# A graph-attention kernel: weighted values in a buffer of their own, source indices copied by GpSimd, destination rows in one transfer

## What was changed

Weighted values go to a new buffer `wt` instead of back into `work`; the gathered row is then only keys and values, without the 8 columns ahead of them. A gather waits for the weighing (`s_wv`) of two stages earlier instead of for the sums. GpSimd copies the ten columns of indices of the next stage out of `src_col` itself; the first stage's are still loaded by a transfer. The destination rows of a stage are loaded in one transfer instead of two. Two tables of the chain stages are bf16. `SLOT` is the width of a gathered row and `ROW` (264) that of a weighted one.

```diff
-KAT, VAT = 8, 8 + D
+KAT, VAT = 0, D
...
-             "chain_same": keep("chain_same", [P, T]), "chain_new": keep("chain_new", [H, 2, T]),
+             "chain_same": keep("chain_same", [P, T], BF16), "chain_new": keep("chain_new", [H, 2, T], BF16),
...
+    def columns(self, u):
+        return slice(u * G, (u + 1) * G) if isinstance(u, int) else ds(u * G, G)
...
     def rows_of_nodes(self, sp, u, par):
-        for i in range(2):
-            lo = self.column(u, i, 0)
-            rows = self.tables["local"][lo:lo + PAIRS] if isinstance(u, int) else self.tables["local"][ds(lo, PAIRS)]
-            sp.dma_start(self.drow[i * WIN:(i + 1) * WIN, par], rows[None].to_broadcast([WIN, PAIRS, P])
-                         ).then_inc(self.s_dr[par], 16)
+        rows = self.tables["local"][self.columns(u)].rearrange("(i q) e -> i (q e)", i=2)
+        sp.dma_start(self.drow[:, par].rearrange("p q e -> p (q e)"),
+                     rows[:, None].to_broadcast([2, WIN, PAIRS * P])).then_inc(self.s_dr[par], 16)
...
-        work = sb("work", [P, 2, 2, PAIRS, SLOT])
+        work, wt = sb("work", [P, 2, 2, PAIRS, SLOT]), sb("weighed", [P, 2, 2, PAIRS, ROW])
...
+        s_taken = sem("taken")
...
         def all_slots(par):
-            return work[:, par].rearrange("e i p x -> e (i p) x")
+            return wt[:, par].rearrange("e i p x -> e (i p) x")
...
             def load_next(u, par):
-                loads.index(sp, u + 1, 1 - par)
                 loads.rows_of_nodes(sp, u + 1, 1 - par)
...
             def stage(u, par, half2, has_a, has_c):      # GpSimd
                 if not has_a:
                     return
-                wait_alone(pool, s_index[par], half2 * 16 + 16, s_ppassed)
+                if isinstance(u, int) and u == 0:
+                    wait_alone(pool, s_index[0], 16, s_ppassed)
+                else:
+                    wait_alone(pool, s_taken, u, s_ppassed)
                 for p in range(PAIRS):
                     if not early(u, 2):
 
-                        wait_alone(pool, s_sum, u * PAIRS + (p + 1 - 2 * PAIRS), s_ppassed)
+                        wait_alone(pool, s_wv, u * PAIRS + (p + 1 - 2 * PAIRS), s_ppassed)
                     for i in range(2):
...
+                if not is_last(u):
+
+                    if has_c:
+                        wait_alone(pool, s_ee, u * PAIRS, s_ppassed)
+                    nc.gpsimd.tensor_copy(si[:, 1 - par], group(k["src_col"], u + 1)).then_inc(s_taken, 1)
...
                     mm = nc.tensor.matmul(ps_s[i * WIN:(i + 1) * WIN, pair_slot(par, p), 0:ROW],
-                                          seg[:, par, i * PAIRS + p], work[:, par, i, p, 0:ROW],
+                                          seg[:, par, i * PAIRS + p], wt[:, par, i, p],
...
             def weigh(par, p):                           # ScalarE
 
                 for i in range(2):
-                    row = work[:, par, i, p]
+                    row, values = wt[:, par, i, p], work[:, par, i, p, VAT:SLOT]
                     for h in range(H):
-                        mul = nc.scalar.activation(row[:, h * HW:h * HW + C], row[:, VAT + h * C:VAT + (h + 1) * C],
+                        mul = nc.scalar.activation(row[:, h * HW:h * HW + C], values[:, h * C:(h + 1) * C],
                                                    ACT.Copy, scale=row[:, h * HW + C:(h + 1) * HW])
...
             def turned_hot(u, par, use):
 
-                v.wait_ge(s_dr[par], use * 32)
+                v.wait_ge(s_dr[par], use * 16)
...
```

More of the change, by code:

```diff
@@ L205, in rows_of_nodes @@
     def rows_of_nodes(self, sp, u, par):
-        for i in range(2):
-            lo = self.column(u, i, 0)
-            rows = self.tables["local"][lo:lo + PAIRS] if isinstance(u, int) else self.tables["local"][ds(lo, PAIRS)]
-            sp.dma_start(self.drow[i * WIN:(i + 1) * WIN, par], rows[None].to_broadcast([WIN, PAIRS, P])
-                         ).then_inc(self.s_dr[par], 16)
+        rows = self.tables["local"][self.columns(u)].rearrange("(i q) e -> i (q e)", i=2)
+        sp.dma_start(self.drow[:, par].rearrange("p q e -> p (q e)"),
+                     rows[:, None].to_broadcast([2, WIN, PAIRS * P])).then_inc(self.s_dr[par], 16)
     def index(self, sp, u, par):
-        col = slice(u * G, (u + 1) * G) if isinstance(u, int) else ds(u * G, G)
-        sp.dma_start(self.si[:, par], self.k["src_col"][:, col]).then_inc(self.s_index[par], 16)
+        sp.dma_start(self.si[:, par], self.k["src_col"][:, self.columns(u)]).then_inc(self.s_index[par], 16)
     def features(self, sp, u, par, p):
@@ L1102, in weigh @@
                 for i in range(2):
-                    row = work[:, par, i, p]
-                    sums = row[:, 0:MAXAT].rearrange("e (h x) -> e h x", h=H)
+                    sums = wt[:, par, i, p, 0:MAXAT].rearrange("e (h x) -> e h x", h=H)
                     mul = nc.vector.tensor_tensor(
-                        sums[:, :, 0:C], row[:, VAT:SLOT].rearrange("e (h c) -> e h c", h=H),
+                        sums[:, :, 0:C], work[:, par, i, p, VAT:SLOT].rearrange("e (h c) -> e h c", h=H),
                         sums[:, :, C:HW].to_broadcast([P, H, C]), ALU.mult)
```

## The computation

```python
def tconv(x, src, dst, edge_attr, ...):          # H = 4 heads, C = 64
    q, k, v = (x @ Wq + bq), (x @ Wk + bk), (x @ Wv + bv)   # each reshaped to (n, H, C)
    e = (edge_attr @ We).reshape(-1, H, C)
    kj, vj = k[src] + e, v[src] + e
    logits = einsum('ehc,ehc->eh', q[dst], kj) / sqrt(C)
    m = segment_max(logits, dst)
    ex = exp(logits - m[dst])
    denom = segment_sum(ex, dst)
    agg = segment_sum(vj * (ex / denom[dst])[:, :, None], dst)
    return agg.reshape(n, H * C) + x @ Ws + bs
```

## Where the time went without the edit

| what | value |
|---|---|
| median time | 2209.21 us |
| the profiled execution: its own time | 2207.72 us |
| its span | 2206.0 us |
| mean granted TensorE clock | 0.947 |
| TensorE, VectorE, ScalarE, GpSimd busy, share of the span | 88%, 72%, 61%, 54% |
| stretch 300 to 350 us (in the first edge pass): TensorE busy | 47.49 us of 50 |
| the same: VectorE, ScalarE, GpSimd busy | 42.47, 40.09, 29.63 us |
| the same: granted clock, DMA engines' busy share | 1.00, 0.85 |

### Its profile

The page is one execution under the profiler, slowest core; times in us unless marked ns, Lnnn a source line. Parts: engine busy times, 40 slices in busy tenths (PEclk is TensorE's granted clock), DMA queues, the critical chain, the costliest instruction groups (busy, mean ns, idle before and its releaser), DMA issues. The chain is left out here.

```text
span 2206.0 us, 51506 instructions
## 1 busy us (share of the span) xinstructions
PE 1932.2 (88%) x9019; PEld 1179.8 (53%) x9020; DVE 1580.0 (72%) x2649; ACT 1343.8 (61%) x4751; POOL 1191.2 (54%) x1203
## 2 busy tenths in 40 slices
PE   5889999999999999498999999999999964399896
PEld 2346655555555555244565555555555544266654
DVE  7668888888888888565888888888888866522221
ACT  1228888887888887222588888888888853121111
POOL 3255655565656556243666556566555534255554
PEclk9999999999999999699999999999999975599998
DMA  5668888888888888665888888888888858523332
GB/s 174 172 195 251 256 255 250 249 251 246 257 249 255 250 246 252 204 193 174 259 246 252 249 254 254 253 253 257 252 251 257 246 180 279 175 44 54 52 53 32
DMA packets 344313, 470.45 MB, mean 213 GB/s; under 512 B 66427, under 2 KB 278883, under 8 KB 344262
## 3 DMA queue, kind: packets, MB, share of 16 engines
q0 software_dynamic: 85440, 230.94, 38.8%
q1 hardware_dynamic: 257982, 238.12, 34.5%
q10 hardware_dynamic: 840, 0.83, 0.1%
HBM read 393.44 MB, written 94.25 MB: 221 GB/s over the span
## 5 line engine op out<-in xcount | busy, mean ns | idle before, releaser
L872 POOL DMA_INDIRECT e_work<-kv_table,e_si x880 | 901.5, 1024 | 600.5 <-PE e_ps_s L929 310.5
L902 PE MATMUL e_ps_e<-e_we,e_ft 112*128 112x256 f32 x3520 | 883.7, 394 | 68.0 <-DMA e_ft<-in_ft 43.4
L982 ACT ACTIVATE e_work<-e_work 128x64 f32<-128x64 f32 x3440 | 868.1, 335 | 11.3
L902 PEld LDWEIGHTS e_ps_e<-e_we,e_ft 112*128 112x128 f32 x3520 | 638.0, 191 | 289.7 <-issue 155.2
L1040 DVE TENSOR_TENSOR e_work<-e_work,e_ps_e 128x1024 f32<-128x1024 f32 x440 | 534.0, 1214 | 47.5 <-DMA e_work<-kv_table,e_si 45.7
L1051 DVE TENSOR_TENSOR e_prod<-e_work,e_ps_q 128x512 f32<-128x512 f32 x440 | 297.9, 677 | 94.7 <-issue 93.5
L914 PE MATMUL e_ps_q<-q,e_hotT 64*128 x880 | 307.2, 429 | 15.7 <-issue 13.9
L1000 ACT COPY e_q_odd<-q 64x256 f32 x440 | 176.7, 402 | 223.8 <-issue 193.2
L917 PE MATMUL e_ps_q<-e_q_odd,e_hotT 64*128 64x256 f32 x880 | 307.5, 430 | 0.0
L1058 DVE TENSOR_REDUCE e_lg<-e_prod 128x8 f32<-128x512 f32 x440 | 299.3, 680 | 3.0
L929 PE MATMUL e_ps_s<-e_work,e_seg 128*64 128x264 f32 x1760 | 296.6, 418 | 1.7 <-issue 1.7
(11 more groups left out here) (268 smaller groups left out, 1452.7 us busy)
## 6 DMA issues: line engine op xcount, KB each, us to landing
e_ft<-in_ft SPq DMA_DIRECT2D x880, 112.0 KB
partials<-e_res SPq DMA_DIRECT2D x440, 132.0 KB
e_drow<-local_dst SPq DMA_DIRECT2D x176, 80.0 KB
e_work<-kv_table,e_si POOLq DMA_INDIRECT x880
kv_table<-first_outs SPq DMA_DIRECT2D x25, 256.0 KB
kv_table<-middle_outs SPq DMA_DIRECT2D x25, 256.0 KB
w<-in_w1x SPq DMA_DIRECT2D x8, 512.0 KB, 7.8
w<-in_w2x SPq DMA_DIRECT2D x8, 512.0 KB, 8.0
```

Source lines behind the costliest of these rows:

```text
L872: nc.gpsimd.indirect_dma_start(work[:, par, i, p, KAT:SLOT], None, tables["kv"], bass.IndirectOffsetOnAxis(si[:, par, g:g + 1], 0), bounds ...
L902: mm = nc.tensor.matmul(ps_e[:, pair_slot(par, p), i], ft[:, par, i, p, c], we[:, c], start=(c == 0), stop=(c == 1))
L982: mul = nc.scalar.activation(row[:, h * HW:h * HW + C], row[:, VAT + h * C:VAT + (h + 1) * C], ACT.Copy, scale=row[:, h * HW + C:(h + 1) * ...
```

## Timing with the edit

New time over old: 1.0045, so close to no change.

| | before | changed |
|---|---|---|
| median time | 2209.36 us (20 runs, 2206.39 to 2213.15) | 2221.16 us (20 runs, 2205.61 to 2244.94) |
| ratio to before, 95% interval | | 1.0045, 1.0025 to 1.0065 |
| the profiled execution: its own time, span | 2207.72, 2206.0 us | 2212.37, 2210.6 us |
| mean granted TensorE clock | 0.947 | 0.939 |
| 300 to 400 us: TensorE busy, DMA share | 93.38 us, 0.85 | 93.77 us, 0.92 |

The change makes the kernel slower by 0.45%. Its runs also spread more: over 25 us even without the one at 2244.94 us, over 1.5% above the fastest, which counts as a slow run and is left out of the ratio; the kernel before spreads over 7 us. The profiled execution is one of the quicker ones of the changed kernel, so its trace shows less than the median loss.

A forecast was written before the change was run, and what follows sets the result against it. TensorE, busy 95%, was taken to bound the two edge passes. Of 0.64 us for each of 88 stages, 0.4 us was expected back, 35 us in all: 2209 less 35 is 2174 us, between 2138 and 2207 us.

The forecast's parts named there:

- The step that failed: SyncE at an edge-pass stage's start: rows take one issue, go out about 0.7 us sooner, wholly issued 1.3 us sooner.
- VectorE's wait falls by more than half: Edge passes: VectorE's idle time for destination rows, 47.2 us in the first pass, was estimated to fall by over half.
- The index transfer: SyncE at an edge-pass stage's start: its 0.56 us issue goes away, so rows and features are issued sooner.
- that sum: Over 88 edge-pass stages: of 0.64 us for each stage (56 us), 0.4 us comes back, 35 us in all.
- The early release: Gathers in the edge passes wait for the weighing, not the sums (146.6 us waited): slack rather than TensorE time.
- The way to the slower side: Edge passes: sooner gathers fill DMA engines; rows, features land 0.2 us/stage later, 18 us, giving 2227 us; slower: chance 0.11.
- The ceiling: Most that TensorE could win back in the edge passes: about 28 us for a pass, 56 us for both.

## Looking back

### Why the prediction was wrong

The kernel was forecast to take 2174 us, 35 us less than before, and between 2138 and 2207 us; it took 2221 us, 0.45% more (interval 0.25 to 0.65%).

**The main cause: loading the destination rows in one transfer put them on 2 DMA engines.** The changed kernel with this load alone put back to two transfers took 2162.8 us, 0.9794 of the time before, against 1.0045 with it: 1.0045 / 0.9794 is 1.026, so the one transfer costs 2.6%, about 56 us. Put alone into the kernel before, it cost 2.2% (2255.3 us against 2207.8). A single transfer of the same bytes whose outermost dimension is 128, not 2, made the changed kernel 2131.1 us, 4% quicker; it leaves out the rows of the stage's other five slots, so half of its destination rows are the wrong ones, but the engines have the same instructions to do. The packet counts show the engines: each transfer of the rows closes with 2 small packets where one of 64 or 128 partitions closes with 16 (2640 = 88 x 30 and 1232 = 88 x 14 small packets apart). The writes to the rows' semaphore say the same: 84 of the 88 transfers show exactly two late ones. The Trainium skill, page DMA: Bandwidth & Descriptors, section "Why a DMA increments its semaphore by 16 and not by 1", says that a transfer runs on the largest number of engines up to 16 that divides the slowest dimension of both sides, and that each engine closes with one write to the semaphore. The trace agrees: the source here was written as [2, 64, 640], and 2 closing writes are seen.

**How it costs.** 160 KB on two engines land late: 9.2 us after their issue in the median, against 5.0 us before. In the worst stage it was 13.0 us; TensorE then idled 3.49 us and the granted clock stood at 0.51 for the next 2 us, and GpSimd, held by the weighing, left the DMA engines at a share of 0.23 a little later. With gathers released late the same transfer shows up as waits for the gathers: 86.8 us in the first pass of the kernel before with the one transfer, 24.2 us without it. That the gathers wait there for their share on the two loaded engines is an inference; nothing here shows the packets of one engine apart from those of another.

**The step that failed** read the rows' transfers by their issue time on SyncE: two issues that took 1.16 us together become one of 0.62, so the rows were to land sooner. It judged a transfer by how soon it is issued and how many bytes it moves and did not look at how its shape spreads. Issued some 0.7 us sooner, the rows then took 9.2 us in place of 5.0 to land. The forecast "VectorE's wait falls by more than half" came out as 80.2 us against 90.7 in the two passes, in fewer and longer waits.

**The index transfer was probably read rightly.** It was said that without it, and with one issue of the rows in place of two, rows and features go out sooner and that this gives back 35 us. With the rows in two transfers and the gathers released by the sums, so that GpSimd's copy of the indices, the new buffer and the bf16 tables alone remained, the kernel took 2160.7 us, 0.9800 of before: 44 us, all of it in the edge passes. The wait for the rows fell from 47.2 to 14.1 us in the first pass. The copy was not parted from the new buffer and the row's place in it, so that the 44 us belong to the copy is argued from the waits, not shown. That the size came near 35 us is then partly luck: that sum also counted on the single issue of the rows.

**The early release was read rightly where the rows are spread.** It was said to give slack and no time: with the rows in two transfers the kernel takes 0.9794 of before with it and 0.9800 without. With the rows on two engines it is worth 3% (1.0045 against 1.0357 with gathers waiting for the sums), for there the gathers land late and slack is what is short.

**The way to the slower side named the wrong cause.** It was that gathers released sooner would crowd out the rows and features. Undoing the early release made the kernel over 60 us slower, not quicker. That 2227 us lies near the measured 2221 us is an accident.

**The ceiling was too low.** It was put at 56 us, from the two waits in front of TensorE's feature products. With the rows in one spread transfer TensorE was busy 33.95 us of 34, and the kernel was 3.5% quicker than before, 77 us. TensorE's busy share before, 47.49 us of 50, said it better: 5% of 88 stages of 17.13 us is 75 us.

**Open.** With the rows on two engines and late gathers, the kernel with index transfers took 2255.3 us and the one with GpSimd's copies and the new buffer 2284.7 us, though these two together help when the rows are spread; nothing run here says why. Nor is it parted why one spread transfer is 31 us quicker than two: it has one issue (0.35 us against 1.20), and it also reads the rows of five slots for all partitions and not of ten.

### What to carry to other kernels

When two transfers are merged into one, look at the outermost dimension of both sides first: a short one in front, as a half or a pair index, can leave most DMA engines out. The number of small packets on the page tells how many engines closed the transfer. Judge a load by when it lands and by what else stands on the same engines, not by its issue, and judge a merged change by undoing one part at a time: here one part won 2% and another lost more than that.

### What the runs showed of the hardware

A badly spread transfer of 160 KB in a stage that moves some 4.3 MB (252 GB/s over 17.1 us) cost 2.2 to 2.6%, and where it showed depended on the slack: as a wait of up to 4.5 us for the rows themselves, or as 241 us of waits for another queue's gathers. The DMA share rises with it although it moves nothing more: with the one transfer alone put into the kernel before, it went from 0.86 to 0.90 between 200 and 850 us, while the throughput fell from 252 to 246 GB/s. The changed kernel's time is also unsteady, over 25 us from run to run. The transfer alone doesn't do that: the four runs of each other kernel with it stay within 9 us, as do those of the kernels with spread rows.
